# Inverse norms seeded on ScalarE, rotary products in one VectorE instruction, ScalarE tables loaded by hand, and a new order of calls in a pipelined eight-core kernel

**Profile.** The page is one execution under the profiler, slowest core; times in us unless marked ns, Lnnn a source line. Parts: engine busy times, 40 slices in busy tenths (PEclk is TensorE's granted clock), DMA queues, the critical chain, the costliest instruction groups (busy, mean ns, idle before and its releaser), DMA issues.

```text
span 469.1 us, 19540 instructions; the slowest of 8 cores (462.4 to 469.1 us)
## 1 busy us (share of the span) xinstructions
PE 432.4 (92%) x8230; PEld 356.0 (76%) x8230; DVE 387.1 (83%) x859; ACT 340.3 (73%) x607; POOL 321.2 (68%) x204
## 2 busy tenths in 40 slices
PE   5475999999999999999989999999999999999982
PEld 4254788878888888888768878888888888887772
DVE  3677898998998999899866998998999899894434
ACT  2343688787887888888756788787888877877654
POOL 3877696696697779669665796697679659454200
PEclk9997999999999999999987999999999999999999
DMA  7704244235224323313524134224223212311200
GB/s 149 188 31 104 48 104 92 83 91 138 60 70 125 90 57 109 98 55 104 92 47 114 49 82 126 57 84 116 78 58 97 75 48 56 82 36 36 68 2 24
DMA packets 32327, 37.84 MB, mean 81 GB/s; under 512 B 5232, under 2 KB 23024, under 8 KB 32240
## 3 DMA queue, kind: packets, MB, share of 16 engines
q1 hardware_dynamic: 32240, 36.58, 30.5%
HBM read 18.21 MB, written 0.26 MB: 39 GB/s over the span
## 4 chain that ended last, share of the span: by engine, by line
PE 88%; DVE 4%; ACT 3%; issue 2%; DMA 1%; SPq 1%; POOL 1%; ACTq 0%; POOLq 0%; DVEq 0%
PE ring L1080 46%; PE pj L1080 16%; PE sc L1080 10%; PE ring L1113 9%; PE ring L1153 5%; DMA qsc_sb<-qsc_dram 1%; PE ring L1229 1%; DVE norm_v L823 1%; SPq L340 1%; ACT sq L576 1%; DVE t L325 0%; POOL w_lo L474 0%; DVE norm_v L833 0%; DVE t L811 0%; ACT L765 0%
## 5 line engine op out<-in xcount | busy, mean ns | idle before, releaser
L506 POOL TENSOR_TENSOR t<-t,norm_r 128x1024 f32<-128x1024 f32 x48 | 90.4, 1904 | 94.6 <-DVE norm_r L794 94.6
L496 POOL TENSOR_TENSOR t<-t 128x1024 f32<-128x1024 f32 x48 | 112.6, 2364 | 3.6 <-DVE t L325 3.4
L576 ACT ACTIVATE sq<-pj 128x512 f32<-128x512 f32 x96 | 57.5, 598 | 37.5 <-PE pj L1080 34.2
L811 DVE TENSOR_TENSOR t<-pj,rot 128x512 f32<-128x512 f32 x96 | 66.1, 689 | 21.1 <-ACT sq L576 20.4
L1080 PEld LDWEIGHTS ring<-pT,v 64*64 64x64 f32 x2304 | 52.9, 137 | 17.2 <-issue 14.6
L325 DVE TENSOR_TENSOR t<-pj,rot 128x512 f32<-128x512 f32 x96 | 65.3, 681 | 0.0
L1080 PE MATMUL ring<-pT,v 64*64 64x32 f32 x2304 | 61.3, 224 | 1.0 <-issue 0.9
L1080 PE MATMUL pj<-w_hi,xs_hi 128*128 128x512 f32 x96 | 46.7, 486 | 16.5 <-DVE xs_lo L953 13.6
L823 DVE TENSOR_REDUCE norm_v<-sq 128x32 f32<-128x2048 f32 x24 | 54.6, 2276 | 0.0
L516 POOL TENSOR_TENSOR pn<-e,den 128x1024 f32<-128x1024 f32 x24 | 45.7, 1904 | 12.4 <-DVE den L887 12.3
L1080 PE MATMUL ring<-pT,v_sb 64*64 64x32 f32 x768 | 51.8, 221 | 1.6 <-issue 1.6
(11 more groups left out here) (119 smaller groups left out, 958.8 us busy)
## 6 DMA issues: line engine op xcount, KB each, us to landing
v<-v_sb SPq DMA_DIRECT2D x96, 128.0 KB, 2.4
wst<-wqkv_dram SPq DMA_DIRECT2D x66, 128.0 KB, 2.5
v<-v_sb SPq DMA_DIRECT2D x84, 64.0 KB, 2.0
wo_sb<-wo_dram SPq DMA_DIRECT2D x24, 128.0 KB, 3.1
wf_sb<-wf_dram SPq DMA_DIRECT2D x18, 134.5 KB, 2.4
wf_sb<-wf_dram SPq DMA_DIRECT2D x6, 134.0 KB, 2.7
qsc_sb<-qsc_dram SPq DMA_DIRECT2D x6, 128.0 KB, 4.2
v<-wqkv_dram SPq DMA_DIRECT2D x6, 128.0 KB, 4.6
```

Of the source, the lines that this page charges most:

```text
L496: nc.gpsimd.tensor_tensor(v, v, t2[:, g, :], ALU.add).then_inc(joined.sem, 1)
L506: nc.gpsimd.tensor_tensor(v, v, norm_r[:, n % NORMS, g * H:g * H + H].unsqueeze(2).to_broadcast([P, H, D]), ALU.mult).then_inc(normed.sem, 1)
L576: nc.scalar.activation(sq[:, c // 2, h:h + 512], pj[c % 2][:], ACT.Square).then_inc(squared.sem, 1)
L811: nc.vector.tensor_tensor(t1[:, n % 2, g, h:h + 512].rearrange("p (h d) -> p h d", h=heads), bank[:].rearrange("p (h d) -> p h d", h=heads ...
```

**Timings so far.**

- measured times: 467.52 and 487.56 us
- the profiled execution: 470.98 us
- its span, slowest core: 469.1 us
- spans of the 8 cores: 462.4 to 469.1 us
- mean granted TensorE clock by core: 0.978 to 0.990
- TensorE busy (PE): 432.4 us, 92%
- VectorE busy (DVE): 387.1 us, 83%
- ScalarE busy (ACT): 340.3 us, 73%
- GpSimd busy (POOL): 321.2 us, 68%

**Computes.**

```python
xn = _layernorm(x)                       # [8, 512, 128]
s = _L0_attn_ref(xn, qkv_w, out_w, out_b)     # one causal attention
g = silu(_L0_ffn_ref(xn, ...))                # six layers, below
return x + s * g

def attn_layer(x, Wqkv, qs, ksc, Wo):    # 16 heads of 64
    q, k, v = split(x @ Wqkv, 3)
    q, k = l2norm(q) * qs, l2norm(k) * ksc
    q = q * cos * scale + rotate_half(q) * sin * scale
    k = k * cos * inv + rotate_half(k) * sin * inv
    return local_attention(q, k, v) @ Wo     # windows of 32, each looks one window back

def ffn_layer(x, g, bln, W1, b1, W2, b2):
    hg = (layernorm(x) * g + bln) @ W1 + b1
    a, gate = split(hg, 2)
    return a * gelu(gate) @ W2 + b2

for i in range(6):
    x = attn_layer(shift_tokens(x), ...) + x
    x = ffn_layer(shift_tokens(x), ...) + x
```

**Patch.**

- Inverse norms: VectorE's chain of nine instructions becomes three. ScalarE takes over the seed, exp(-0.5 ln v), and its square, in three small instructions (`roots`), and VectorE does one Newton step behind it.
- Rotary products: the two VectorE instructions for each 512 columns become one with twice the elements. The sine table is rolled by half a head, and GpSimd's `join` reads the sine products with the halves swapped.
- ScalarE's function tables are loaded by explicit instructions at fixed places of a slot; the small instruction that made the exponential's table load is gone.
- The calls of TensorE, VectorE, ScalarE and SyncE and the order and banks of `JOBS` are changed. All four projections of a step now lie in one slot, the causal attention comes one slot closer, and there is one slot less. GpSimd's order stays.

Lists and declarations are cut at "...".

```diff
@@ -31,9 +31,8 @@
 ...
 A_SCALE = float(1.0 / np.sqrt(np.float32(C)))
-RSQRT_MAGIC = float(0x5F3759DF)
-CUBIC = float(np.sqrt(np.float32(0.375)))
-CHAIN = 9
+EXP_TABLES, GELU_TABLES, SILU_TABLES = "natural_log_exp_and_others", "gelu_and_others", "silu_and_others"
+CHAIN = 3
 NORMS = 2
 ...
@@ -55,7 +54,7 @@
 ...
 CAUSAL = STEPS - 1
-DRAIN = 7
+DRAIN = 6
 SLOTS = range(-5, STEPS + DRAIN)
 ...
@@ -80,48 +79,48 @@
 BANKS = 4
-BANK = {"Q": (0, 2,),
+BANK = {"Q": (3, 2,),
         "K": (0, 1,),
-        "PT": (0, 2,),
-        "V": (1, 3,),
+        "PT": (0, 3,),
+        "V": (1, 2,),
         "GATE": (1,),
 ...
         "U": (0, 3,),
-        "A_QKV": (2,),
-        "A_SCORES": (3,),
+        "A_QKV": (1,),
+        "A_SCORES": (2,),
         "A_PT": (3,),
-        "A_MIX": (2,),
+        "A_MIX": (3,),
         "A_OUT": (0,),
-        "MEAN": (1,),
-        "VAR": (2,),
+        "MEAN": (0,),
+        "VAR": (3,),
         "SPREAD": (1,),
-        "ATTN": (1,)}
+        "ATTN": (0,)}
 ...
 for s in SLOTS:
-    JOBS += [("Q", s - 2, 1),
-             ("K", s - 2, 0),
-             ("K", s - 2, 1),
-             ("A_OUT", s - 4, 0),
-             ("VAR", s - 4, 0),
-             ("A_SCORES", s - 1, 0),
-             ("A_MIX", s - 2, 0),
-             ("SPREAD", s - 4, 0),
-             ("PT", s - 3, 0),
-             ("PT", s - 3, 1),
-             ("GATE", s - 4, 0),
-             ("U", s - 3, 0),
-             ("U", s - 3, 1),
-             ("VALUE", s - 4, 0),
-             ("V", s - 2, 0),
-             ("OUT", s - 4, 0),
-             ("ATTN", s - 3, 0),
-             ("V", s - 2, 1),
+    JOBS += [("V", s - 2, 1),
              ("A_QKV", s, 0),
+             ("A_PT", s - 1, 0),
              ("MEAN", s - 3, 0),
              ("Q", s - 1, 0),
-             ("A_PT", s - 1, 0)]
+             ("Q", s - 1, 1),
+             ("K", s - 1, 0),
+             ("K", s - 1, 1),
+             ("A_SCORES", s, 0),
+             ("VAR", s - 3, 0),
+             ("A_OUT", s - 3, 0),
+             ("A_MIX", s - 1, 0),
+             ("PT", s - 2, 0),
+             ("SPREAD", s - 3, 0),
+             ("PT", s - 2, 1),
+             ("GATE", s - 3, 0),
+             ("VALUE", s - 3, 0),
+             ("U", s - 2, 0),
+             ("U", s - 2, 1),
+             ("V", s - 1, 0),
+             ("OUT", s - 3, 0),
+             ("ATTN", s - 2, 0)]
 JOBS = [job for job in JOBS if (causal if job[0].startswith("A_") else valid)(job[1])]
 ...
@@ -180,9 +179,10 @@
 ...
-        sq, t1, t2 = sb("sq", [P, 2, HD]), sb("t1", [P, 2, 2, HD]), sb("t2", [P, 2, HD])
+        sq, t12 = sb("sq", [P, 2, HD]), sb("t12", [P, 3, 2, HD])
+        t1, t2 = t12[:, 0:2], t12[:, 2]
         norm_r = sb("norm_r", [P, NORMS, 2 * H])
-        norm_v, norm_a, norm_p, norm_y, norm_z = (sb(f"norm_{k}", [P, 2 * H]) for k in "vapyz")
+        norm_v, norm_a, norm_p, norm_y, norm_l = (sb(f"norm_{k}", [P, 2 * H]) for k in "vapyl")
 ...
@@ -230,6 +229,7 @@
 ...
+        roots_made = signal("roots_made", 3)
         roped, reduced, norms_made = signal("roped", 4), signal("reduced", 1), signal("norms_made", CHAIN)
 ...
@@ -492,8 +484,9 @@
 ...
                 pool.wait_ge(roped.sem, roped.of(n, 2 * g + 2))
-                v = t1[:, n % 2, g, :]
-                nc.gpsimd.tensor_tensor(v, v, t2[:, g, :], ALU.add).then_inc(joined.sem, 1)
+                v = t1[:, n % 2, g, :].rearrange("p (h s d) -> p h s d", h=H, s=2)
+                turned = t2[:, g, :].rearrange("p (h s d) -> p h s d", h=H, s=2)[:, :, ::-1, :]
+                nc.gpsimd.tensor_tensor(v, v, turned, ALU.add).then_inc(joined.sem, 1)
 ...
@@ -645,11 +638,28 @@
 ...
-            def warm_exp(n):
-                if not valid(n):
-                    return
-                nc.scalar.activation(warm[:, 2 + n:3 + n], warm[:, 0:1], ACT.Exp)
+            def exp_tables(n):
+                if valid(n) or causal(n):
+                    nc.scalar.preload_act_table_set(EXP_TABLES)
+            def gelu_tables(n):
+                if valid(n) or causal(n):
+                    nc.scalar.preload_act_table_set(GELU_TABLES)
+            def roots(n, i):
+                if not valid(n):
+                    return
+                if i == 0:
+                    act.wait_ge(norms_made.sem, norms_made.of(n, 1))
+                    nc.scalar.activation(norm_l[:], norm_v[:], ACT.Ln).then_inc(roots_made.sem, 1)
+                    return
+                act.wait_ge(roots_made.sem, roots_made.of(n, i))
+                if i == 1:
+                    nc.scalar.activation(norm_y[:], norm_l[:], ACT.Exp, scale=-0.5).then_inc(roots_made.sem, 1)
+                else:
+                    nc.scalar.activation(norm_a[:], norm_y[:], ACT.Square).then_inc(roots_made.sem, 1)
 ...
@@ -727,42 +737,45 @@
 ...
             round_input(0)
-            act.wait_ge(s_zero, 1)
-            nc.scalar.activation(warm[:, 1:2], warm[:, 0:1], ACT.Exp)
+            nc.scalar.preload_act_table_set(EXP_TABLES)
             for s in SLOTS:
+                first_weights_high(s, 1)
+                gelu(s - 4, 1)
                 gelu(s - 4, 2)
-                warm_exp(s - 3)
+                exp_tables(s - 3)
                 values_copy(s - 2, 0)
                 values_out(s - 3, 0)
+                roots(s - 1, 0)
+                roots(s - 1, 1)
                 values_out(s - 3, 1)
+                roots(s - 1, 2)
                 input_high(s)
                 exponentials(s - 2)
-                first_weights_high(s, 1)
                 square(s, 0)
 ...
                 causal_qkv(s)
+                causal_pT(s - 1)
                 square(s, 1)
                 queries(s - 1, 0)
+                first_weights_high(s, 3)
                 queries(s - 1, 1)
 ...
                 square(s, 2)
-                causal_pT(s - 1)
                 keys(s - 1, 0)
                 keys(s - 1, 1)
+                causal_mixed(s - 1)
                 square(s, 3)
-                causal_mixed(s - 1)
                 causal_exp(s)
-                next_weights_high(s - 1)
+                gelu_tables(s - 2)
                 probabilities_out(s - 2, 0)
+                next_weights_high(s)
                 probabilities_out(s - 2, 1)
                 gelu(s - 3, 0)
-                gelu(s - 3, 1)
-                first_weights_high(s, 3)
-            nc.scalar.activation(warm[:, STEPS + 2:STEPS + 3], warm[:, 0:1], ACT.Silu)
+            nc.scalar.preload_act_table_set(SILU_TABLES)
             y = input_of(STEPS)
 ...
@@ -774,25 +787,6 @@
 ...
         def _(dve):
-            def chain(n, i):
-                v, a, p, y, z = norm_v[:], norm_a[:], norm_p[:], norm_y[:], norm_z[:]
-                if i == 1:
-                    return nc.vector.tensor_scalar(y.bitcast(I32), v.bitcast(I32), -0.5, RSQRT_MAGIC, ALU.mult, ALU.add)
-                if i == 2:
-                    return nc.vector.tensor_tensor(a, y, y, ALU.mult)
-                if i == 3:
-                    return nc.vector.scalar_tensor_tensor(out=p, in0=a, scalar=CUBIC, in1=v, op0=ALU.mult, op1=ALU.mult)
-                if i == 4:
-                    return nc.vector.scalar_tensor_tensor(out=a, in0=p, scalar=-1.25 / CUBIC, in1=p, op0=ALU.add, op1=ALU.mult)
-                if i == 5:
-                    return nc.vector.scalar_tensor_tensor(out=z, in0=a, scalar=1.875, in1=y, op0=ALU.add, op1=ALU.mult)
-                if i == 6:
-                    return nc.vector.tensor_tensor(a, z, z, ALU.mult)
-                if i == 7:
-                    return nc.vector.scalar_tensor_tensor(out=p, in0=a, scalar=-0.5, in1=v, op0=ALU.mult, op1=ALU.mult)
-                return nc.vector.scalar_tensor_tensor(out=norm_r[:, n % NORMS], in0=p, scalar=1.5, in1=z, op0=ALU.add, op1=ALU.mult)
             def rope(n, c):
 ...
@@ -806,12 +800,12 @@
 ...
                     dve.wait_ge(joined.sem, joined.of(n - 1, g + 1))
-                tab = rot[:, n // NT % 2, :, n % NT, g, :]
-                bank, heads = pj[c % 2], H // 2
-                nc.vector.tensor_tensor(t1[:, n % 2, g, h:h + 512].rearrange("p (h d) -> p h d", h=heads),
-                                               bank[:].rearrange("p (h d) -> p h d", h=heads),
-                                               tab[:, 0].unsqueeze(1).to_broadcast([P, heads, D]), ALU.mult)
-                turned_product(nc.vector, n, g, h, bank[:]).then_inc(roped.sem, 1)
+                bank, heads = pj[c % 2], 512 // D
+                both = [P, 2, heads, D]
+                nc.vector.tensor_tensor(t12[:, n % 2:3:2 - n % 2, g, h:h + 512].rearrange("p k (h d) -> p k h d", h=heads),
+                                        bank[:].rearrange("p (h d) -> p h d", h=heads).unsqueeze(1).to_broadcast(both),
+                                        rot[:, n // NT % 2, :, n % NT, g, :].unsqueeze(2).to_broadcast(both),
+                                        ALU.mult).then_inc(roped.sem, 1)
 ...
@@ -833,11 +827,15 @@
 ...
+                if i == 1:
```

(136 more changed lines are left out.)

**After the run.** Slower: a run takes 15.0% more time than it did.

The changed kernel took 532.93 to 546.55 us in 11 runs, median 542.13 us. The kernel before took 467.52 to 490.56 us beside it. The ratio is 1.1499, 95% interval 1.1286 to 1.1713: 15% slower. In some executions of any of these kernels one half of the chip shows a lower clock and the time is some per cent longer, so ratios are taken from the other, undisturbed runs alone (467.52 and 467.81 us for the kernel before, 532.93 to 540.57 us for the changed one). The profiled execution took 537.46 us; its slowest core, again core 1, has a span of 535.7 us.

What follows compares the result with a forecast made beforehand. The prediction took TensorE to bound the full slots, so time could be won only in the filling (0 to 2 us) and emptying (2 to 5 us): about -5 us on a typical 469 us, 464.5 us, range 455 to 474 us.

Steps and rivals of the forecast that it cites:

- the full slots stay full: Middle, 180 to 220 us: TensorE busy 40.00 of 40.00 us; no multiplication added or removed, neither VectorE nor ScalarE holds it.
- The rival that was named: Norms' round trip over ScalarE or closer pairs idle TensorE 0.5 us in 24 slots: +12 us, 476 us; over 2% slower 0.14.
- VectorE's saving: VectorE, each slot: loses some 1.7 of roughly 15.4 us, from rotary products and chain instructions.
- One rotary instruction of twice the elements: VectorE: replaces a pair of 688 + 681 ns, takes 1.2 to 1.25 us, saving about 0.5 us a step over four pairs.
- the six chain instructions: VectorE's inverse norms: six instructions of about 0.19 us removed, saving about 1.2 us more a step.
- this relief buys nothing by itself: Full slots: VectorE's relief wins no time there by itself; it only pays for the tighter order.
- The filling: Pipeline's start, TensorE busy 13.85 of 26 us: 0 to 2 us saved on waits for the input's low part, 13.6 us.
- the emptying: Last 24 us, TensorE busy 14.20: earlier feed-forward output and causal attention should save 2 to 5 us.

**Why the prediction was wrong.**

The prediction was 464.5 us, within 455 to 474 us, with slower by over 2% at 0.14; the kernel took 542.13 us, against 467.5 to 490.6 us of the kernel before, 15% slower.

**The main cause is the new order in which SyncE issues its transfers.** SyncE copies the two halves of each step's attention values for TensorE and loads the weights ahead of their use. This hunk of the change does not stand in the diff ahead:

```diff
             for s in SLOTS:
-                load_pieces(s + 4, 3)
+                duplicate_values(s + 4, 1)
                 load_pieces(s + 5, 0)
-                duplicate_values(s + 4, 1)
                 load_pieces(s + 5, 1)
-                duplicate_values(s + 5, 0)
                 load_pieces(s + 5, 2)
+                duplicate_values(s + 4, 0)
+                load_pieces(s + 5, 3)
```

It puts the copies of the first half of the values (`duplicate_values(..., 0)`) behind those of the second half and behind the weight loads of the slot. With those copies issued first, the weight loads next and the copies of the second half last, and everything else as changed, the kernel took 474.8 to 478.7 us: 1.5% above the kernel before instead of 15%. This is called the mended issue order below. Put by itself into the kernel before, the new issue order made 573.7 us (one run) of about 472 us.

**It costs by two routes that hide each other.** The first is the copies. SyncE issues twelve transfers from 245.67 us on, the copies of the first half last of all; they land at 255.62 us, and TensorE has idled for 1.7 us by then. In 15 of the 20 steps of the first five layers TensorE starts on the values 0.1 us after the last of these copies has landed; in the kernel before they have landed 1.9 to 4.2 us ahead in 22 of 24 steps. The second is the weight loads, which come late as well: ScalarE waits for them (39.5 us in 18 times, 4.1 us in the kernel before) with the second half of the transposed probabilities behind it in its queue. With both sets of copies moved to the front the kernel took 506.5 us (median of four runs 516 us); with ScalarE's rounding of the weights moved behind the probabilities as well, 484.9 to 488.9 us; with the rounding moved alone, 535.6 to 543.6 us, so nothing.

**Most waits were paid again in the clock.** TensorE idles for 1.7 to 3.3 us ahead of the values, and behind most of these waits the granted clock of the next 6 us is 0.52 to 0.64: most of that stretch is at 1.2 GHz, the lower of its two levels, and not at 2.4. Behind three of the 13 such waits in the full slots, one of 2.6 us among them, it stayed at the full clock; why is open. In the changed kernel 137 multiplications took 6.63 us behind a wait and 3.96 us without one. Over the whole span 45.4 us of the 66.6 us lost on core 1 are idle time and 21.2 us longer busy time, half as much again. The Trainium skill, page "TensorE: Matmul & The Clock Gate", section "HAM oscillation — how this bites in real kernels", describes a kernel in which each wait for a DMA lets the clock fall, so that the next piece of work starts slow; this trace agrees for ten of those 13 waits, with a mean clock of 0.893 instead of 0.980 on core 1.

**The step that failed: that the full slots stay full.** The prediction took it that TensorE, busy for 40.00 of 40.00 us, had nothing to lose in the middle but about 0.5 us a slot from the round trip of the norms or the closer calls, 12 us in all. It looked at the orders of TensorE, VectorE and ScalarE, and left out SyncE's, which the change alters in six lines. It also had no term for the clock. What the runs show in its place is a wait of TensorE of 1.7 to 3.3 us in most slots that load weights, and the lower clock behind it. Its sum would have needed the time from the second half's copy on ScalarE to the landing of the last transfer. In the changed kernel that is 245.65 to 255.62 us, 10.0 us; in the kernel before it is 212.83 to about 217.3 us, 4.4 us, as both sets of copies are issued right behind their halves:

```profile
208.08 0.54 SPq L377 DMA_DIRECT2D v<-v_sb  x1
208.66 0.58 SPq L378 DMA_DIRECT2D v<-v_sb  x1
209.28 1.20 SPq L381 DMA_DIRECT2D v<-v_sb  x2
...
212.86 0.54 SPq L377 DMA_DIRECT2D v<-v_sb  x1
213.44 0.76 SPq L378 DMA_DIRECT2D v<-v_sb  x1
214.26 1.20 SPq L381 DMA_DIRECT2D v<-v_sb  x2
```

The issue of the last of these ends at 215.46 us, it lands at about 217.3 us, and TensorE begins on these values at about 220.7 us. The slack is some 3.4 us, and the four issues of loads and four of copies that the new order puts in between take 5.6 us (248.17 to 253.82 us in the changed kernel). The difference, 2.2 us, is near the 2.4 us that TensorE stood in a slot of the kernel before with the new issue order alone.

**The rival that was named is not the cause.** The prediction's way to a slower kernel was the round trip of the inverse norms over ScalarE, or the pairs of calls that now stand closer. The kernel before with the new arithmetic alone took 474.9 us against 468.3 to 472.9 us, and TensorE showed no such wait in the full slots. And the kernel with the mended issue order has both, the round trip and the closer calls, and is 1.5% slower, not 15%.

**VectorE's saving.** One rotary instruction of twice the elements was put at 1.2 to 1.25 us and takes 1.224 us, instead of 688 + 681 ns. The whole saving was put at 1.7 us a step; it is 25.3 us over 24 steps, 1.05 us. The durations alone would have given more, as instructions of VectorE can start before the one ahead has ended: in the kernel before, rotary products of 0.69 and 0.68 us start at 212.80 and 213.41 us and the next instruction at 214.01 us, so a pair holds the engine for 1.21 us; in the changed kernel one of 1.22 us starts at 245.41 us and the next at 246.55 us, 1.14 us. Counted so, from start to next start, the rotary products save 5.9 us in all, 0.25 us a step instead of 0.5, and the six chain instructions 26.0 us, 1.1 us a step, near the 1.2 that was put: they depend on each other and start 0.22 us apart (207.82, 208.04, 208.26 us). Some 6.6 us are lost again, as less of the other instructions' time is overlapped. That this relief buys nothing by itself held: with the new arithmetic alone the kernel was not faster.

**The ends.** The filling was to give 0 to 2 us, and the emptying 2 to 5 us. In the filling the waits for the low part of the input fell from 13.6 to 8.0 us, but no time was won: TensorE has 172 multiplications instead of 171 between 12 and 38 us, and with the mended issue order the first feed-forward output is written at 73.3 to 76.0 us on the eight cores, in the kernel before at 74.1 to 76.2 us. The emptying lost 5 us instead. In the kernel with the mended issue order, as in the changed one, the last slots still load ScalarE's tables by hand with no function between them, on the chain that sets the end. The chain of the changed kernel:

```profile
523.95 1.28 ACT L647
...
525.24 1.28 ACT L643
...
526.53 1.28 ACT L647
...
527.82 1.28 ACT L643
...
529.11 1.28 ACT L778
```

Four of these five are of no use there: 5.1 us, where the kernel before had one load at this place. VectorE's last write of a feed-forward output stands at these places in the kernel before, the changed one and the one with the mended order (spans 469.1, 535.7 and 472.9 us):

```profile
459.89 0.73 DVE L947 SCALAR_TENSOR_TENSOR xs<-ring,wf_sb,ls 64x128 f32<-64x128 f32 x2 [0.18 <-PE ring L1080]
```

```profile
521.31 0.73 DVE L945 SCALAR_TENSOR_TENSOR xs<-ring,wf_sb,ls 64x128 f32<-64x128 f32 x2 [0.43 <-PE ring L1072]
```

```profile
458.58 0.73 DVE L945 SCALAR_TENSOR_TENSOR xs<-ring,wf_sb,ls 64x128 f32<-64x128 f32 x2 [0.44 <-PE ring L1072]
```

From its end to the end of the span are 8.5 us in the kernel before (8.4 to 9.5 on the eight cores) and 13.6 or 13.7 us on all cores of the other two. With the new arithmetic alone, in the old order of calls, it is 13.5 or 13.6 us on seven of the eight cores and 14.5 us on the other, so the cost came with the new arithmetic, whose loads are on the chain, and not with the order. With the mended order 1.5% is left, 3.8 us between the two profiled executions, and the 5.1 us of these loads are enough for it; a kernel without them was not run.

**What to carry to other kernels.**

A diff that moves calls of the engine that issues transfers is costed like any other: add up the issue times of all that stands ahead of a transfer, add its landing, and compare with the moment its reader asks, with the slack read from the trace before. Read the whole diff for such lines: here they were six. Where an engine is full, ask first what could make it wait; on TensorE ask also what the clock adds: here the whole loss was one and a half times the added idle time, and in one slot more than twice the wait. An instruction put at a fixed place of a slot also runs in the slots that empty the pipeline, where nothing hides it: here that cost 5 us. When one repair gives back half, look in the new chain for the second route before giving up the theory: two late things that end together hide each other, and repairing one may show nothing.

**What the runs showed of the hardware that was not expected.**

One issue of a 64 or 128 KB copy mostly takes SyncE 0.5 to 0.6 us, and one of a load 0.4 to 1.31 us, while a copy lands 2.0 (64 KB) or 2.4 us (128 KB) after its issue begins. Twelve issues from 245.67 to 253.82 us took 8.1 us, more than three times the 2.4 us from one issue to its landing. The Trainium skill, page "DMA: Bandwidth & Descriptors", section "Issuing engines are not separate DMA queues", says that the time on the sequencer to initiate a DMA "is usually small relative to the DMA itself". In this trace it is a quarter to three tenths of one such copy, and over a row of twelve it is the larger part; here the measurement decides.

A load of ScalarE's tables takes 1.28 us in all 54 places of the slots, also when the next instruction is another load.

The idle time of TensorE alone did not decide whether its clock fell: 1.7 us of it was followed by 0.64 of the full clock at 255.70 us, and 2.6 us of it by the full clock at 183.00 us.
